# Two attention layers on one core: the eight-group stages behind the cross loops written out, without a staging copy, and with two orders changed

**Profile.** How to read it: one execution, slowest core, us unless ns; L and a number is a source line. 1 busy time by engine, 2 the same in 40 slices (tenths; PEclk the granted TensorE clock), 3 DMA queues, 4 the chain that set the end, 5 groups by cost and what they waited for, 6 DMA issues and landing times. The chain is left out here.

```text
span 1839.2 us, 57224 instructions
## 1 busy us (share of the span) xinstructions
PE 1684.8 (92%) x20868; PEld 1352.6 (74%) x20868; DVE 1321.5 (72%) x3011; ACT 1149.9 (63%) x1501; POOL 628.7 (34%) x577
## 2 busy tenths in 40 slices
PE   4688779999999999999997689999999999999994
PEld 4544457878888888888885468888888888888873
DVE  3566477888888888888873457777777777777755
ACT  2255566666666666666665546666666666666662
POOL 1377554545555555555520211111111111111103
PEclk9899989999999999999999789999999999999998
DMA  3000055565555555555550256666666666666630
GB/s 92 1 0 0 1 116 141 128 144 139 139 138 139 138 139 139 138 140 140 137 109 12 72 131 141 138 138 139 138 139 138 139 140 138 139 139 141 131 67 21
DMA packets 92241, 206.97 MB, mean 113 GB/s; under 512 B 53532, under 2 KB 59452, under 8 KB 92156
## 3 DMA queue, kind: packets, MB, share of 16 engines
q1 hardware_dynamic: 90188, 204.85, 50.1%
q10 hardware_dynamic: 1968, 0.96, 0.2%
HBM read 51.83 MB, written 0.92 MB: 29 GB/s over the span
## 5 line engine op out<-in xcount | busy, mean ns | idle before, releaser
L987 DVE TENSOR_REDUCE c_part_max<-ps 128x1 f32<-128x500 f32 x1344 | 828.0, 670 | 242.0 <-PE ps L1100 232.6
L1020 ACT ACTIVATE c_probs<-ps 125x896 f32<-125x896 f32 x768 | 700.8, 917 | 218.4 <-PE ps L1124 137.2
L1124 PEld LDWEIGHTS ps<-c_q_op,c_k_op 103*125 103x125 f32 x3072 | 429.6, 189 | 152.5 <-issue 65.2
L1100 PE MATMUL ps<-c_k_hi,c_q_blk 128*128 128x500 f32 x1344 | 503.2, 444 | 3.9 <-DVE c_k_lo L978 1.5
L1124 PE MATMUL ps<-c_q_op,c_k_op 103*125 103x224 f32 x3072 | 482.0, 286 | 26.2 <-issue 12.8
L936 POOL TENSOR_TENSOR c_q_op<-c_q_parts,quad_mask 96x224 fp32r<-96x224 f32 x256 | 135.3, 558 | 891.4 <-DMA c_q_parts<-oT_all 672.3
L1140 PE MATMUL ps<-c_probs,c_v_op 125*32 125x168 f32 (+1 forms) x12288 | 324.3, 262 | 0.0
L1140 PEld LDWEIGHTS ps<-c_probs,c_v_op 125*32 125x32 f32 x12288 | 284.5, 111 | 43.3 <-ACT c_probs L1020 14.8
L1100 PEld LDWEIGHTS ps<-c_k_hi,c_q_blk 128*128 128x128 f32 x1344 | 226.2, 190 | 77.6 <-DVE c_part_max L987 52.8
L1081 PE MATMUL ps<-c_ctxT,wk 128*128 128x500 f32 x384 | 199.1, 604 | 0.5 <-ACT c_ctxT L1027 0.5
L1112 PE MATMUL ps<-wv,c_ctxT 128*125 128x128 f32 x1536 | 193.6, 276 | 0.0
(11 more groups left out here) (141 smaller groups left out, 1368.8 us busy)
## 6 DMA issues: line engine op xcount, KB each, us to landing
c_k_op<-c_k_hi SPq DMA_DIRECT2D x512, 187.5 KB, 5.4
c_raw<-in_ctx_dram SPq DMA_DIRECT2D x64, 750.0 KB
c_k_op<-c_k_lo SPq DMA_DIRECT2D x256, 187.5 KB, 5.3
c_q_parts<-q_hi SPq DMA_DIRECT2D x512, 7.0 KB
c_q_parts<-oT_all SPq DMA_DIRECT2D x256, 7.0 KB
x_all<-in_x_dram SPq DMA_DIRECT2D x1, 896.0 KB, 6.2
out_dram<-p_yb SPq DMA_DIRECT2D x8, 112.0 KB, 1.8
w<-in_L_xattn_ff_w_dram ACTq DMA_DIRECT2D x1, 256.0 KB, 6.7
```

What stands on the lines that cost most here:

```text
L987: nc.vector.tensor_reduce(part_max[:, i // 3, i % 3:i % 3 + 1], ps[:, 4 + i % 3, 0:JB], AX.X, ALU.max).then_inc(m["max_done"], 1)
L1020: nc.scalar.activation(probs[(NT * u + n) % NB][:, :].rearrange("p (a n) -> p a n", a=2), ps[0:JP, 2 * k:2 * k + 2, 0:2 * GT], ACT.Exp).th ...
L1100: nc.tensor.matmul(ps[:, 4 + a, 0:JB], rows, k_hi[:, JB * a:JB * a + JB], start=True, stop=True).then_inc(m["max_scored"], 1)
L1124: mm = nc.tensor.matmul(ps[0:JP, 2 * k + g // 2, GT * (g % 2):GT * (g % 2) + GT], k_op[u][:, g, JP * n:JP * n + JP], q_op[u][:, g, :, :].r ...
```

**Timings so far.**

| what | before |
|---|---|
| measured time, median of 3 | 1841.54 us |
| the profiled execution's own time | 1840.95 us |
| its span | 1839.2 us |
| busy: TensorE, its weight loads, VectorE, ScalarE, GpSimd | 1684.8, 1352.6, 1321.5, 1149.9, 628.7 us |
| granted TensorE clock, mean | 0.973 of full |

**Reference program.**

```python
# layer 0
ed_out = _merge(jnp.einsum('bhtj,bhjd->bhtd', wei2, v2)) @ ed_wproj + ed_bproj
result = result + ed_out
result = result + (h @ ff_w2 + ff_b2)
# layer 1, with q = the result of layer 0
q_ = (q @ Wq + bq).reshape(b, lq, N_HEAD, qh)
...
out = jnp.einsum('bhqk,bkhd->bqhd', attn, v_).reshape(b, lq, V_DIM)
out = out @ Wo + bo
x = q + out
mu = jnp.mean(x, axis=-1, keepdims=True)
var = jnp.mean(jnp.square(x - mu), axis=-1, keepdims=True)
return (x - mu) / jnp.sqrt(var + LN_EPS) * ln_g + ln_b
```

**Patch.** All of `after_cross`, for both layers. The loop and the credits go: all 8 groups are written out, and the first groups leave out the waits that have nothing to wait for. `oT` and its copy go: TensorE transposes the sums straight from `oT_all`. In layer 0 the query half (`transpose_y` to `low_queries`) of group i is put into step i + 1, with PSUM bank 5 of its own for the transposed rows, while both groups' `aoT` share bank 4. In layer 1 GpSimd raises the variances of group i to the power -1/2 before it applies gain and offset of group i - 1.

```diff
-    CREDIT = {"ao_done": 2 * UP, "ao_tr": 1, "proj": 1, "y_tr": 2, "y_kept": 2, "y_done": 1, "q_store": 1,
-              "qp": 2, "q_low": 2, "xh": 2 * UP, "gained": 2, "offset": 2, "stored0": 16, "stored1": 16}
-    def stage(act, i, u):
-        act.wait_ge(*value("turned", UP * (i - 1)))
-        nc.scalar.activation(oT[u][:, :, :], s["oT_all"][:, :, bass.ds(i * UT, UT)], ACT.Copy
-                             ).then_inc(m["staged"], 1)
+    def done(name, i, per=1):
+        return m[name], per * (i + 1)
...
-    def turn_sums(pe, i, u, first):
-        pe.wait_ge(*value("staged", i + 1))
+    def turn_sums(pe, i, u):
         for p in range(UP):
-            if not first:
-                pe.wait_ge(*value("ao_done", 2 * UP * (i - 2) + 2 * p + 2))
+            if i >= 2:
+                pe.wait_ge(m["ao_done"], 2 * UP * (i - 2) + 2 * p + 2)
+            t0 = i * UT + PT * p
             for k in range(GH):
                 mm = nc.tensor.transpose(ps[0:PT, 2 * u + p, 128 * k:128 * k + 128],
-                                         oT[u][:, k, PT * p:PT * p + PT], s["ident"][:, :])
+                                         s["oT_all"][:, k, t0:t0 + PT], s["ident"][:, :])
             mm.then_inc(m["turned"], 1)
     def transpose_ao(pe, i, u):
-        pe.wait_ge(*value("ao_done", 2 * UP * (i + 1)))
+        pe.wait_ge(*done("ao_done", i, 2 * UP))
+        if i >= 1:
+            pe.wait_ge(*done("aoT_done", i - 1))
         for p in range(UP):
-            mm = nc.tensor.transpose(ps[:, 4 + u, PT * p:PT * p + PT],
+            mm = nc.tensor.transpose(ps[:, 4, PT * p:PT * p + PT], ...
     def transpose_y(pe, i, u):
-        pe.wait_ge(*value("y_done", i + 1))
-        pe.wait_ge(*value("q_store", i))
+        pe.wait_ge(*done("y_done", i))
+        if i >= 1:
+            pe.wait_ge(*done("yT_done", i - 1))
         for p in range(UP):
-            mm = nc.tensor.transpose(ps[:, 7, PT * p:PT * p + PT], ...
+            mm = nc.tensor.transpose(ps[:, 5, PT * p:PT * p + PT], ...
...
-    def tensor_step(pe, i, u, left):
-        project_out(pe, i, u)
-        if left >= 1:
+    def tensor_step(pe, i, has):
+        u = i % 2
+        if has(0):
+            project_out(pe, i, u)
+        if layer == 0 and has(-1):
+            transpose_y(pe, i - 1, 1 - u)
+        if has(1):
             transpose_ao(pe, i + 1, 1 - u)
-        if layer == 0:
-            transpose_y(pe, i, u)
-        if left >= 2:
-            turn_sums(pe, i + 2, u, False)
-        if layer == 0:
-            project_queries(pe, i, u)
+        if has(2):
+            turn_sums(pe, i + 2, u)
+        if layer == 0 and has(-1):
+            project_queries(pe, i - 1, 1 - u)
+    def scalar_step(act, i, has):
+        u = i % 2
+        if layer == 0 and has(-1):
+            read_yT(act, i - 1, 1 - u)
+        if has(1):
+            read_aoT(act, i + 1, 1 - u)
+        if layer == 0 and has(-1):
+            high_queries(act, i - 1, 1 - u)
+    def vector_step(dve, i, has):
+        u = i % 2
+        if has(0):
+            add_residual(dve, i, u)
+            if layer == 1:
+                variances(dve, i, u)
+        if has(2):
+            normalise_sums(dve, i + 2, u)
+        if layer == 0 and has(-1):
+            low_queries(dve, i - 1, 1 - u)
+        elif layer == 1 and has(0):
+            normalise(dve, i, u)
+    def gpsimd_step(pool, i, has):
+        u = i % 2
+        if layer == 0:
+            if has(0):
+                keep_residual(pool, i, u)
+        else:
+            if has(0):
+                reciprocal_deviation(pool, i, u)
+            if has(-1):
+                gain_and_offset(pool, i - 1, 1 - u)
+    def steps(eng, step):
+        for i in range(-2, NU + 1):
+            step(eng, i, lambda k, i=i: 0 <= i + k < NU)
...
-    with nc.Block() as block:
-        @block.gpsimd
-        def _(pool):
-            for name, credit in CREDIT.items():
-                pool.sem_inc(m[name], credit)
```

More of the change, by code:

```diff
@@ L1428, in two @@
         return [sb(f"{name}{u}", shape) for u in range(2)]
-    oT = two("oT", [128, GH, UT])
     rden = two("rden", [PT, UP, G, GH])
@@ L1443, in after_cross @@
     yb = two("yb", [PT, UP, C])
-    names = ["staged", "turned", "rden_done", "ao_done", "ao_tr", "aoT_done", "proj", "y_done", "y_kept",
+    names = ["turned", "rden_done", "ao_done", "ao_tr", "aoT_done", "proj", "y_done", "y_kept",
              "y_tr", "yT_done", "qp", "q_store", "q_hi", "q_low", "st", "ag", "ve_done", "rs",
              "xh", "gained", "offset", "stored0", "stored1", "gates"]
-    CREDIT = {"ao_done": 2 * UP, "ao_tr": 1, "proj": 1, "y_tr": 2, "y_kept": 2, "y_done": 1, "q_store": 1,
-              "qp": 2, "q_low": 2, "xh": 2 * UP, "gained": 2, "offset": 2, "stored0": 16, "stored1": 16}
     m = own.enter_context(semaphores(nc, f"p{layer}_", names))
@@ L1454, in after_cross @@
     out_pairs = out.rearrange("b t d -> (b t) d").rearrange("(n p) d -> p n d", p=PT)
-    def value(name, k):
-        return m[name], k + CREDIT.get(name, 0)
-    def stage(act, i, u):
-        act.wait_ge(*value("turned", UP * (i - 1)))
-        nc.scalar.activation(oT[u][:, :, :], s["oT_all"][:, :, bass.ds(i * UT, UT)], ACT.Copy
-                             ).then_inc(m["staged"], 1)
-    def read_aoT(act, i, u, first):
-        act.wait_ge(*value("ao_tr", i + 1))
-        if not first:
-            act.wait_ge(*value("proj", i - 1))
-        nc.scalar.activation(aoT[u][:, :], ps[:, 4 + u, 0:UT], ACT.Identity, bias=v_bias
-                             ).then_inc(m["aoT_done"], 1)
+    def done(name, i, per=1):
+        return m[name], per * (i + 1)
@@ L1474, in read_yT, with read_aoT @@
+    def read_aoT(act, i, u):
+        act.wait_ge(*done("ao_tr", i))
+        if i >= 2:
+            act.wait_ge(*done("proj", i - 2))
+        nc.scalar.activation(aoT[u][:, :], ps[:, 4, 0:UT], ACT.Identity, bias=v_bias).then_inc(m["aoT_done"], 1)
     def read_yT(act, i, u):
-        act.wait_ge(*value("y_tr", i + 1))
-        act.wait_ge(*value("qp", i - 1))
-        nc.scalar.activation(yT[u][:, :], ps[:, 7, 0:UT], ACT.Copy).then_inc(m["yT_done"], 1)
+        act.wait_ge(*done("y_tr", i))
+        if i >= 2:
+            act.wait_ge(*done("qp", i - 2))
+        nc.scalar.activation(yT[u][:, :], ps[:, 5, 0:UT], ACT.Copy).then_inc(m["yT_done"], 1)
@@ L1479, in high_queries @@
     def high_queries(act, i, u):
-        act.wait_ge(*value("qp", i + 1))
-        act.wait_ge(*value("q_low", i - 1))
+        act.wait_ge(*done("qp", i))
+        if i >= 2:
+            act.wait_ge(*done("q_low", i - 2))
         nc.scalar.activation(q32[u][:, :], ps[:, 7, 0:UT], ACT.Identity, bias=q_bias, scale=q_scale
                              ).then_inc(m["q_store"], 1)
-        act.wait_ge(*value("q_store", i + 1))
-        nc.scalar.activation(s["q_hi"][:, bass.ds(i * UT, UT)], q32[u][:, :], ACT.Copy
-                             ).then_inc(m["q_hi"], 1)
@@ L1489, in turn_sums @@
-    def turn_sums(pe, i, u, first):
-        pe.wait_ge(*value("staged", i + 1))
+        act.wait_ge(*done("q_store", i))
+        nc.scalar.activation(s["q_hi"][:, i * UT:i * UT + UT], q32[u][:, :], ACT.Copy).then_inc(m["q_hi"], 1)
+    def turn_sums(pe, i, u):
         for p in range(UP):
-            if not first:
-                pe.wait_ge(*value("ao_done", 2 * UP * (i - 2) + 2 * p + 2))
+            if i >= 2:
+                pe.wait_ge(m["ao_done"], 2 * UP * (i - 2) + 2 * p + 2)
+            t0 = i * UT + PT * p
@@ L1501, in transpose_ao @@
         for p in range(UP):
-            mm = nc.tensor.transpose(ps[:, 4 + u, PT * p:PT * p + PT],
-                                     ao[u][:, p, :, :, :].rearrange("p g k d -> p (g k d)"),
+            mm = nc.tensor.transpose(ps[:, 4, PT * p:PT * p + PT], ao[u][:, p, :, :, :].rearrange("p g k d -> p (g k d)"),
                                      s["ident"][0:PT, 0:PT])
@@ L1507, in project_out @@
     def project_out(pe, i, u):
-        pe.wait_ge(*value("aoT_done", i + 1))
-        pe.wait_ge(*value("y_done", i))
+        pe.wait_ge(*done("aoT_done", i))
+        if i >= 1:
+            pe.wait_ge(*done("y_done", i - 1))
         for p in range(UP):
@@ L1515, in transpose_y, with normalise_sums @@
     def transpose_y(pe, i, u):
-        pe.wait_ge(*value("y_done", i + 1))
-        pe.wait_ge(*value("q_store", i))
+        pe.wait_ge(*done("y_done", i))
+        if i >= 1:
+            pe.wait_ge(*done("yT_done", i - 1))
         for p in range(UP):
-            mm = nc.tensor.transpose(ps[:, 7, PT * p:PT * p + PT], y[u][:, p, :], s["ident"][0:PT, 0:PT])
+            mm = nc.tensor.transpose(ps[:, 5, PT * p:PT * p + PT], y[u][:, p, :], s["ident"][0:PT, 0:PT])
         mm.then_inc(m["y_tr"], 1)
     def project_queries(pe, i, u):
-        pe.wait_ge(*value("yT_done", i + 1))
+        pe.wait_ge(*done("yT_done", i))
+        if i >= 1:
+            pe.wait_ge(*done("q_store", i - 1))
```

(108 more changed lines are left out.)

**Effect.** The kernel now needs 0.72% less time.

| | before | after |
|---|---|---|
| measured time, median of 5 runs of each | 1840.18 us (1836.35 to 1842.33) | 1825.73 us (1823.31 to 1834.17) |
| ratio | | 0.9928, 95% interval 0.9913 to 0.9944 |
| the profiled execution's own time | 1840.95 us | 1834.17 us |
| its span | 1839.2 us | 1832.4 us |

The kernel became 0.72% faster: 13.2 us of 1840.18, by the interval 10.3 to 16.0 us (the medians alone differ by 14.45). The profiled execution of after was the slowest of its five, so its span understates the gain. The terms are therefore read inside the two stages.

What follows compares the result with a forecast made beforehand. It took short dependent instructions, with no engine full, to set the end of the two stages behind the cross loops. Starts 4.6 us plus layer 0's steps 7, layer 1 zero: 11.6 us saved, so 1830 us, range 1824.5 to 1835.

Steps and rivals of the forecast that it cites:

- Layer 0's steps: Layer 0's seven steps between residual additions: 3.74 us each falls to 2.7, just above TensorE's busy time, saving 7 us.
- The starts: Start of both stages, last sums copied to first transposes: 2.3 us saved in each, 4.6 in all.
- the credit block: Start of each stage, before ScalarE begins to stage: dropping this block saves 1.4 us.
- the first staging copy: Start of each stage: not staging the first group saves 0.9 us, half of 1.79.
- The last query half: End of layer 0's stage: the last group's query half stays as a tail of about 4 us.
- Layer 1: Layer 1's groups and end: VectorE's work unchanged, moved power gives little, last gain waits partly hidden; net zero.
- The forecast's rival: Both stages: written-out code waits, layer 0's steps stay 3.74 us, 16 groups lose 0.5 us each; about 1845 us; slower: 0.02.

**Why the prediction was right.**

**The outcome.** The kernel went from 1840.18 to 1825.73 us, ratio 0.9928 (0.9913 to 0.9944), inside the range of 1824.5 to 1835 and near the 1830 that was forecast. The main cause is layer 0's query half running one group later: with that alone put back into its own step, the seven steps between the residual additions took 23.91 us in the one execution profiled, against 15.93 to 16.41 in the five profiles of kernels that have it one group later (16.20 in the kernel after). Second come the starts of both stages, 3.50 and 3.97 us shorter. The third part, the moved power, worked against both: it cost layer 1 3.6 us against the kernel before.

**Layer 0's steps: right mechanism, gain forecast too small.** The forecast was that the serial round through the query half made a step, and that 2.7 us, just above TensorE's 2.52 us of work in a 3.40 us step, would remain: 7 us saved. It measured 2.31 us and 9.96 us. TensorE is the fullest engine now (busy 2.29 of 2.29 us in one step, 15.08 of 16.20 in all seven), and ScalarE does not set the step: with its copy put back it was busy for 13.58 us instead of 9.56 and the steps took 15.93. But TensorE's busy time fell with the step: at a clock of 1.00 in both, the same 116 matmuls of these steps were busy for 16.69 us in the kernel before (its second profile) and for 15.08 in the kernel after. So the 2.52 us read in a step with waits was too high for a floor. That matmuls without waits between them overlap more would explain it; that was not tried. Part of the 9.96 is not the later query half: with that undone the steps still were 26.16 - 23.91 = 2.25 us shorter than before. Before, the stretch ran at a granted clock of 0.93; in a second execution of the kernel before it ran at 1.00 and took 25.24 us, so about 0.9 us of the 2.25 goes to the clock and 1.3 us is left for the loop and the staging, which were not taken apart here.

**The starts: the block was right, the clock was missed.** The forecast gave 1.4 us for the credit block and 0.9 for the first staging copy, 2.3 us a stage. With the copy alone put back, ScalarE began 0.90 us after the last sums instead of 2.24, so the block cost 1.34 us in layer 0; in layer 1 the same two times were 0.90 and 2.55 us, so 1.65. But the same run's starts were 7.10 and 7.84 us against 4.90 without the copy: 2.2 and 2.9 us. The first transposes then ran at a granted clock of 0.76 and 0.60, where the kernel after had 1.00. Runs of the same start without the copy show what the clock is worth: 5.77 us at 0.78 and 5.60 at 0.81, against 4.90 at 1.00. So 0.7 to 0.9 us of each start's gain is a faster clock, which the forecast had not in its sum. With the copy, all six starts profiled ran at 0.60 to 0.81, after 2.4 to 4.1 us in which TensorE did nothing; without it, seven of ten ran at 1.00 and three at 0.78 to 0.81, all after the same 1.45 us, so that both starts of the kernel after were at 1.00 is partly luck, and what decides it is not shown. At like clocks (0.76 and 0.78) the copy itself cost 7.10 - 5.77 = 1.33 us, not 0.9.

**The last query half: right.** It was forecast to stay at about 4 us; 3.99 became 3.84.

**Layer 1: the term that failed.** The forecast said that VectorE's work was unchanged, so moving GpSimd's power up would give little, net zero. The steps became longer, 23.18 to 26.00 us, and the end too, 4.74 to 5.48: 3.56 us lost. The count of instructions did not change, but their durations did: in the old order GpSimd waited while VectorE normalised, in the new one it applies the gain and offset of the group before at that moment. The pair of normalising instructions then took 1.3 us instead of 0.59. With the power put back, everything else as after, the steps took 22.55 us and the end 4.73; the kernel took 1824.92 us, in runs beside which the kernel before took 1846.74 (ratio 0.9892, 0.9868 to 0.9916, of which the windows show only a part). That it is the overlap and not the order follows from one run in which the power stayed up but the gain was held until VectorE had normalised: the steps took 22.35 us and the normalising instruction 340 ns in the median. Nor is it TensorE's clock, 0.83 in these steps: a second profile of the kernel after had 0.87 there and the same 26.01 us. The Trainium skill, page "SBUF — State Buffer", section "Who interferes with whom", states that a VectorE `tensor_scalar` can enter a mode that takes the port pair shared with GpSimd, and that whichever of the two issues first holds it for its whole instruction while the other is blocked. By that rule the normalising instructions wait for gain and offset, and the trace agrees: 740 ns in the median against 338 and an end 0.08 us after the offset's.

**The sum.** Starts 7.5, steps of layer 0 10.0, its tail 0.15, layer 1's steps and end -3.6: 14.0 us by the profiles of one execution of each kernel, 13.2 by a second such pair, 13.2 by the timed runs (10.3 to 16.0). The forecast's 11.6 came near partly by luck: two terms were too small by about 6 us together, and a third that was put at nothing was a loss of 3.6.

**The forecast's rival.** It was that written-out instructions wait for their code, at 0.5 us a group, a price that came from no row. No step shows it: layer 0's are nearly full of TensorE's work, and with GpSimd in the old order layer 1's are 3.22 us against 3.31 before.

**What stays open.** Outside the two stages the span differs by some 10 us between executions of either kernel: 1763.8 to about 1775 us in three of the kernel before, 1760.3 to 1774.2 in six of the kernel after. What drives this is not shown. On the chip where edited kernels were timed, that rest was 5 to 6 us shorter for them than for the kernel before, in the medians; so it is not ruled out that the new code helps outside its stages there, though in the five runs of each kernel behind the measured ratio the stages account for the gain. Nor is it shown why the start of a stage was granted full speed in some executions and less in others.

**What to carry to other kernels.**

Where no engine is full, look for the serial round that closes a step, and put a part of it one group later: here the step then fell to the busy time of the fullest engine, and even below the busy time read before. Before moving a GpSimd operation, look at what VectorE does in the new place: an unchanged list of VectorE instructions can take longer beside GpSimd. When the time moves as forecast, still compare the terms: here a loss of 3.6 us hid behind two gains that were larger than forecast.

**What the runs showed that was not expected.**

- Beside GpSimd some VectorE instructions slow down and others do not. In the run in which GpSimd applies the gain only when VectorE has normalised, two timelines of one step, VectorE and GpSimd:

```profile
1801.79 0.49 DVE L1565 BATCH_NORM_STATS2 p_stats<-p_y 112x6 f32<-112x128 f32 x2
...
1802.70 0.35 DVE L1570 TENSOR_SCALAR p_ve<-p_mv 112x2 f32<-112x2 f32 x1
```

```profile
1801.50 0.73 POOL L1599 TENSOR_TENSOR p_yg<-p_yhat,rows 112x256 f32<-112x256 f32 x1 [0.94 <-DVE p_yhat L1577]
1802.31 0.72 POOL L1605 TENSOR_TENSOR p_yb<-p_yg,rows 112x256 f32<-112x256 f32 x1
```

  The statistics run beside the gain in 0.49 us, as they do with GpSimd idle. The small `tensor_scalar` runs beside the offset in 0.35 us and ends as the offset ends (1803.05 and 1803.03); in the kernel after, where GpSimd is idle at that point, it takes 0.17.
- The same start of the same code was granted a mean clock of 1.00 in some executions and 0.78 to 0.81 in others (levels of 2.4 and 1.2 GHz mixed), after the same 1.45 us of idle TensorE (seven starts and three); it was worth 0.7 to 0.9 us.
